# Moving a second attention's preparation from a block of its own into the attention's program

### What is the reference?

```python
x = x + _L0_ffn_ref(_L0_cond_ref(x, cond_2048, Wq, Wo), w_router, w_gate, w_up, w_down)
x = x + _L1_ffn_ref(_L1_cond_ref(x, cond_2048[:, None, :], W_emb, b_emb, g_norm, W_qkv, g_q, g_k, W_out), ...)

def _L1_cond_ref(x, emb, W_emb, b_emb, g_norm, W_qkv, g_q, g_k, W_out):   # 8 x 256 rows of 512, 16 heads
    scale_shift = emb @ W_emb + b_emb
    scale, shift = jnp.split(scale_shift, 2, axis=-1)
    xn = _rms_norm(x, g_norm) * (1.0 + scale) + shift
    q, k, v = heads of xn @ W_qkv
    q, k = _rms_norm(q, g_q), _rms_norm(k, g_k)
    attn = softmax(q k^T * d ** -0.5)
    o = attn @ v
    return o + o @ W_out
```

### Which lines change?

The separate block is gone. The conditions' vectors, x and the weights are loaded by the attention's own queue in another order: vectors, x of batch 0, both halves of `w_emb`, two thirds of `w_qkv`, the small vectors, the last third, x of the other batches, `w_out`. `w_emb` and the first weights have buffers in `XTh` and `XTl`, which are written only later. TensorE multiplies by the first half of `w_emb` before x of batch 0 is turned, and by the second after. The norm of batch 0 is computed by itself; the squares of the other batches, the split of `w_out` and their norms are a step `others` behind batch 0's preparation. VectorE splits the three parts of `w_qkv` between the modulation's vectors and batch 0's low parts (`modulate`). The semaphores of the first attention are cleared by POOL in the routed stage. The diff, cut:

```diff
-    walk([(m,) for m in pre + values], opening, b1=b0, b2=b0)
+    walk([(m,) for m in pre + values] + [("others",)], opening, b1=b0, b2=b0)
     walk([("nat", s) for s in range(c.slots)] + [("shift",)], opening, b1=b0)
+    walk([("all_set",)], opening, b2=b0)
     walk([(m,) for m in pre], opening, b2=b1)
     walk(head, opening, b0, b1)
...
+        sems = []
+        def sem(name):
+            sems.append(nc.alloc_semaphore(name=f"a0_{name}"))
+            return sems[-1]
+        a = Attention(nc, ctx, "a0", c, g.ident, sem)
...
+                nc.clear_and_free_semaphores(before)
...
-        p_in, p_act, p_dve, p_pe = sem("p_in"), sem("p_act"), sem("p_dve"), sem("p_pe")
-        q_in = [sem(f"q_in{i}") for i in range(6)]
...
-        with ExitStack() as setup:
...
-            with nc.Block() as block:
...
+        spare = [half[:, :, :].rearrange("p k s -> p (k s)").bitcast(F32)[:, 4 * i * T0:4 * (i + 1) * T0].rearrange("p (k f) -> p k f", k=KF)
+                 for half in (g.XTh, g.XTl) for i in range(2)]
+        emb = spare[0:2]
+        ws = spare[2:4] + [QK[:, :, :, :].rearrange("p a b f -> p (a b) f"),
+                           a.V[1][:, :, :, :].rearrange("p t h d -> p (t h d)").rearrange("p (k f) -> p k f", k=KF)]
+        high = [wqh[:, :, i * T0:(i + 1) * T0] for i in range(3)] + [woh[:, :, :]]
+        low = [wql[:, :, i * T0:(i + 1) * T0] for i in range(3)] + [wol[:, :, :]]
+        cn = a.CS[0:NB, 0:2, :].rearrange("b a f -> b (a f)")
+        vrow = a.CS[0:3 * KF, 2, 0:P]
+        condT, vec = sb("condT", [P, KF, NB], F32), sb("vec", [P, 3, KF], F32)
...
+                for k, buf in enumerate((a.B[0][96:97, :, :], a.B[1][96:97, :, :], a.V[0][:, :, :, :])):
+                    nc.gpsimd.memset(buf, 1.0).then_inc(ones_set, 1)
+                    pool.wait_ge(ones_set, k + 1)
                 rows(Batch(0, 0))
+                pool.wait_ge(w_lo, 4)
+                nc.gpsimd.memset(a.V[1][:, :, :, :], 1.0).then_inc(ones_set, 1)
+                pool.wait_ge(ones_set, 4)
                 rows(Batch(0, 1))
...
+                xrows = g.xd[0:NT * P, :].rearrange("(t p) f -> p t f", p=P)
+                def load_x(b):
+                    sp.dma_start(g.x1[:, 2 * b:2 * b + 2, :], xrows[:, 2 * b:2 * b + 2, :]).then_inc(x_in[b], 16)
+                def load_w(i, to, w):
+                    sp.dma_start(to, w.rearrange("(k p) f -> p k f", p=P)).then_inc(q_in[i], 16)
+                sp.dma_start(cn, cond).then_inc(p_in, 16)
+                sp.dma_start(vrow[0:2 * KF, :], b_emb.rearrange("(k p) -> k p", p=P)).then_inc(p_in, 16)
+                sp.dma_start(vrow[2 * KF:3 * KF, :], g_norm.rearrange("(k p) -> k p", p=P)).then_inc(p_in, 16)
+                load_x(0)
+                for i in range(2):
+                    load_w(4 + i, emb[i], w_emb[:, i * T0:(i + 1) * T0])
+                for i in range(2):
+                    load_w(i, ws[i], w_qkv[:, i * T0:(i + 1) * T0])
+                for j in range(4):
+                    for i, v in enumerate((g_q, g_k)):
+                        sp.dma_start(gcol[32 * j:32 * j + 32, i:i + 1], v.rearrange("(p a) -> p a", a=1)).then_inc(g_in, 16)
+                sp.dma_start(a.SEL[:, :, :], sel).then_inc(g_in, 16)
+                load_w(2, ws[2], w_qkv[:, 2 * T0:3 * T0])
+                for b in range(1, NB):
+                    load_x(b)
+                load_w(3, ws[3], w_out)
...
+                def emb_products(i):
+                    pe.wait_ge(q_in[4 + i], 16)
+                    for o in range(KF):
+                        for k in range(KF):
+                            mm = nc.tensor.matmul(a.bt[1][:, (i * KF + o) * NB:(i * KF + o + 1) * NB],
+                                                  emb[i][:, k, o * P:(o + 1) * P], condT[:, k, :],
+                                                  start=(k == 0), stop=(k == KF - 1))
+                    mm.then_inc(emb_made, 1)
+                pe.wait_ge(p_in, 16 * 3)
+                for k in range(KF):
+                    mm = nc.tensor.transpose(a.bt[0][:, k * NB:(k + 1) * NB], cn[:, k * P:(k + 1) * P], g.ident[0:NB, 0:NB])
+                mm = nc.tensor.transpose(a.bt[0][:, KF * NB:KF * NB + 3 * KF], vrow, g.ident[0:3 * KF, 0:3 * KF])
+                mm.then_inc(turned, 1)
+                pe.wait_ge(vec_set, 2)
+                emb_products(0)
...
+                def after_x(n, uses):
+                    x_turned(n, uses, 1)
+                    if n.first:
+                        emb_products(1)
                 def project(n, uses, t, j):
 
+                    if n.first and t == 0:
+                        pe.wait_ge(w_lo, j + 1)
...
+                             "all_set": lambda n: pe.wait_ge(w_lo, 4),
...
+                def squares(b):
+                    act.wait_ge(x_in[b], 16)
+                    for t in (2 * b, 2 * b + 1):
+                        if t >= 4:
+                            act.wait_ge(squared, t - 3)
+                        nc.scalar.activation(a.EX[t % 4][:, :], g.x1[:, t, :], ACT.Square,
+                                             accum_out=rstd[:, t:t + 1]).then_inc(squared, 1)
+                def w_split(i):
+                    act.wait_ge(q_in[i], 16)
+                    nc.scalar.activation(high[i], ws[i], ACT.Copy, scale=WS).then_inc(w_hi, 1)
+                def others(n):
+                    for b in range(1, NB):
+                        squares(b)
+                    w_split(3)
+                    act.wait_ge(var_set, 4)
+                    nc.scalar.activation(rstd[:, 2:NT], rstd[:, 2:NT], ACT.Sqrt).then_inc(rstd_set, 1)
+                squares(0)
+                act.wait_ge(var_set, 2)
+                nc.scalar.activation(rstd[:, 0:2], rstd[:, 0:2], ACT.Sqrt).then_inc(rstd_set, 1)
+                for i in range(3):
+                    w_split(i)
+                act.wait_ge(mod_step, 4)
...
+                def variance(t0, t1, k):
+                    dve.wait_ge(squared, t1)
+                    V.tensor_scalar(rstd[:, t0:t1], rstd[:, t0:t1], 1.0 / T0, EPS, ALU.mult, ALU.add).then_inc(var_set, 1)
+                    dve.wait_ge(var_set, k + 1)
+                    V.reciprocal(rstd[:, t0:t1], rstd[:, t0:t1]).then_inc(var_set, 1)
+                def w_split(i):
+                    dve.wait_ge(w_hi, i + 1)
+                    V.scalar_tensor_tensor(out=low[i], in0=ws[i], scalar=WS, in1=high[i],
+                                           op0=ALU.mult, op1=ALU.subtract).then_inc(w_lo, 1)
+                def others(n):
+                    w_split(3)
+                    variance(2, NT, 2)
+                def modulation():
+                    dve.wait_ge(emb_made, 2)
+                    ss = a.bt[1][:, 0:2 * KF * NB].rearrange("p (s k b) -> p s k b", s=2, k=KF)
+                    over = lambda ap: ap.unsqueeze(2).to_broadcast([P, KF, NB])
+                    V.tensor_tensor(sh[:, :, :], ss[:, 1, :, :], over(vec[:, 1, :]), ALU.add).then_inc(mod_step, 1)
+                    V.tensor_tensor(gs[:, :, :], ss[:, 0, :, :], over(vec[:, 0, :]), ALU.add).then_inc(mod_step, 1)
+                    dve.wait_ge(mod_step, 2)
+                    V.scalar_tensor_tensor(out=gs[:, :, :], in0=gs[:, :, :], scalar=1.0, in1=over(vec[:, 2, :]),
+                                           op0=ALU.add, op1=ALU.mult).then_inc(mod_step, 1)
+                    dve.wait_ge(g_in, 16 * 9)
+                    V.tensor_scalar(gcol[:, 0:1], gcol[:, 0:1], float(D ** -0.5), None, ALU.mult).then_inc(mod_step, 1)
+                    dve.wait_ge(mod_step, 4)
+                dve.wait_ge(turned, 1)
+                V.tensor_copy(condT[:, :, :], a.bt[0][:, 0:KF * NB].rearrange("p (k b) -> p k b", k=KF)).then_inc(vec_set, 1)
+                V.tensor_copy(vec[:, :, :], a.bt[0][:, KF * NB:KF * NB + 3 * KF].rearrange("p (s k) -> p s k", s=3)).then_inc(vec_set, 1)
+                dve.wait_ge(vec_set, 2)
+                variance(0, 2, 0)
...
+                    if isinstance(n.idx, int) and n.idx < 2:
+                        dve.wait_ge(rstd_set, n.idx + 1)
...
+                    if n.first and u == 0:
+                        modulation()
+                        for i in range(3):
+                            w_split(i)
+                        dve.wait_ge(ones_set, 3)
...
+                             "others": others, "all_set": lambda n: dve.wait_ge(ones_set, 4),
```

More of the change, by code:

```diff
@@ L116, with __init__ @@
 class Attention:
-    def __init__(self, nc, ctx, tag, core, ident):
+    def __init__(self, nc, ctx, tag, core, ident, sem):
         self.nc, self.c, self.ident = nc, core, ident
@@ L129, in __init__ @@
         ps = lambda name: ctx.enter_context(nc.psum_tensor(f"{tag}_{name}", [P, 512], F32))
-        sem = lambda name: ctx.enter_context(nc.semaphore(f"{tag}_{name}"))
         self.A = [sb(f"A{i}", [c.k_t, c.heads, c.n], c.dt) for i in range(2)]
@@ L376, in layer0_attention @@
     with ExitStack() as ctx:
-        a = Attention(nc, ctx, "a0", c, g.ident)
```

(50 more changed lines are left out.)

### What does the profiler show before the change?

How to read it: one execution, slowest core, us unless ns; L and a number is a source line. 1 busy time by engine, 2 the same in 40 slices (tenths; PEclk the granted TensorE clock), 3 DMA queues, 4 the chain that set the end, 5 groups by cost and what they waited for, 6 DMA issues and landing times. The chain is left out here.

```text
span 2156.0 us, 33026 instructions
## 1 busy us (share of the span) xinstructions
PE 1704.8 (79%) x10731; PEld 1011.0 (47%) x10731; DVE 1079.7 (50%) x2009; ACT 619.3 (29%) x1152; POOL 274.1 (13%) x343
## 2 busy tenths in 40 slices
PE   5788888883059999356787787795599999999998
PEld 1232323321036666132344444354477777777776
DVE  5455555543433333134455555553466665665665
ACT  0343333441332222221433434341321111111111
POOL 3111111101822222201111111000000000000000
PEclk7899999996579999756798998996699999999999
DMA  4122221102944444611111111114500000000000
GB/s 147 45 55 55 54 54 54 40 11 82 356 141 83 82 82 82 174 50 30 32 39 40 39 39 39 22 29 95 133 1 10 10 0 10 10 10 0 10 10 10
DMA packets 113345, 122.00 MB, mean 57 GB/s; under 512 B 40389, under 2 KB 79193, under 8 KB 113209
## 3 DMA queue, kind: packets, MB, share of 16 engines
q1 hardware_dynamic: 96872, 86.63, 14.2%
q0 software_dynamic: 15632, 34.30, 7.6%
q10 hardware_dynamic: 768, 0.13, 0.0%
HBM read 61.17 MB, written 29.96 MB: 42 GB/s over the span
## 5 line engine op out<-in xcount | busy, mean ns | idle before, releaser
L1770 ACT ACTIVATE d_SG<-d_bank 128x256 f32<-128x256 f32 x264 | 101.4, 384 | 380.6 <-PE d_bank L1707 301.6
L301 DVE TENSOR_REDUCE a_NM<-a_bn 128x1 f32<-128x512 f32 x256 | 163.3, 685 | 83.9 <-PE a_bn L215 80.6
L1805 DVE SCALAR_TENSOR_TENSOR d_HF<-d_bank,d_SG 128x256 f32<-128x256 f32 x264 | 112.2, 425 | 170.6 <-ACT d_SG L1770 152.3
L283 ACT ACTIVATE a_EX<-a_bt 128x512 f32<-128x512 f32 x256 | 143.9, 596 | 149.5 <-PE a_bt L234 149.1
L252 PE MATMUL a_bc<-a_EX,a_V 128*64 128x512 f32 x512 | 143.1, 638 | 0.0
L215 PE MATMUL a_bn<-a_B,a_A 97*128 97x512 f16 x256 | 99.4, 421 | 46.6 <-DVE a_NM L301 28.8
L1812 DVE TENSOR_TENSOR d_H_l<-d_HF,d_H_h 128x256 f16<-128x256 f32 x264 | 112.4, 426 | 9.0
L234 PE MATMUL a_bt<-a_A,a_B 98*128 98x512 f16 x256 | 91.7, 388 | 19.3 <-ACT a_EX L283 17.4
L301 DVE TENSOR_REDUCE c_NM<-c_bn 128x2 f32<-128x512 f32 x128 | 81.0, 681 | 44.9 <-PE c_bn L215 41.2
L864 PE MATMUL b_TX<-identh,R 128*128 128x128 f16 x312 | 24.2, 221 | 91.7 <-DVE b_wdl L1020 90.3
L215 PEld LDWEIGHTS a_bn<-a_B,a_A 97*128 97x128 f16 x256 | 22.6, 98 | 157.6 <-DVE a_NM L301 113.6
(11 more groups left out here) (346 smaller groups left out, 4013.6 us busy)
## 6 DMA issues: line engine op xcount, KB each, us to landing
R<-slot_rows SPq DMA_DIRECT2D x39, 264.0 KB, 2.7
b_stage<-in_L_ffn_w_gate SPq DMA_DIRECT2D x8, 704.0 KB, 7.4
b_stage<-in_L_ffn_w_up SPq DMA_DIRECT2D x8, 704.0 KB, 7.1
a_xb<-in_x SPq DMA_DIRECT2D x8, 512.0 KB, 3.6
a_A<-a_H SPq DMA_DIRECT2D x64, 64.0 KB, 2.9
a_B<-a_H POOLq DMA_DIRECT2D x64, 64.0 KB, 2.6
a_CT<-a_CS SPq DMA_DIRECT2D x32, 128.0 KB
b_stage<-in_L_ffn_w_down SPq DMA_DIRECT2D x8, 512.0 KB, 5.4
```

The source lines that it names most:

```text
L283: nc.scalar.activation(self.EX[s % 4][:, :], self.bt[s % 2][:, :], ACT.Exp).then_inc(self.exp_done, 1)
L301: self.nc.vector.tensor_reduce(self.NM[:, s * cols:(s + 1) * cols], self.bn[s % 2][:, :].rearrange("p (k n) -> p k n", k=cols), AX, ALU.ma ...
L1770: nc.scalar.activation(SG[k % 3][:, :], GU[(f + 3) % 4][:, 0:CH], ACT.Silu, scale=1.0 / WS).then_inc(silu, 1)
L1805: V.scalar_tensor_tensor(out=HF[:, :], in0=b[:, CH:2 * CH], scalar=1.0 / WS, in1=SG[k % 3][:, :], op0=ALU.mult, op1=ALU.mult).then_inc(mul ...
```

### How fast was the old version?

| what | value |
|---|---|
| median of 3 runs | 2156.58 us (2155.98 to 2329.12) |
| the profiled execution: its own time, its span | 2158.13 us, 2156.0 us |
| granted TensorE clock, share of full speed, mean | 0.89 |
| busy share PE, DVE, ACT, POOL | 79%, 50%, 29%, 13% |
| last instruction of the routed stage in the trace, on POOL | begins at 884.65 us |
| squares of the 16 tiles of x (L1132, ACT) | 906.71 to 916.43 us |
| splits of four weights, high part (L1137, ACT), four of 1.89 us | 916.52 to 923.81 us |
| splits of four weights, low part (L1165, DVE), four of about 2.29 us | 918.44 to 927.34 us |
| first step of the attention's program: x scaled (L1329, DVE) | 944.01 us |
| first two x steps: turned (L1222, PE); scaled and shifted (L1290, ACT) | 944.95 to 946.92; 946.19 to 949.95 us |

### What happened to the run time?

Faster: a run takes 1.2% less time than it did.

The changed kernel takes 2129.11 us (median of 4 runs, 2126.98 to 2132.22) against 2156.39 us before: ratio 0.9875, 95% interval 0.9856 to 0.9895, so 27 us or 1.25% less. One of the four runs of the kernel before was slow (2329.12 us); the ratio and its interval leave it out. The profiled execution took 2130.47 us, its span is 2129.0 us.

What follows compares the result with a forecast made beforehand. The prediction took the changed part to be bound by a chain of loads, TensorE alone and short steps that no single engine fills. Its terms, 2156.6 - 24.3 + 0.4, gave 2132.7, told as 2133 us, range 2124 to 2143.

Steps and rivals of the forecast that it cites:

- The products wait for buffers that the weight splits give back.: Before the change, products with w_emb start at 927.50 us, taking 7.00 and 6.97, though needing only conditions and w_emb.
- A chain that no single engine fills.: Where the change acts, the bound is a chain: loads, then TensorE alone, then a few short steps.
- The first projection starts at 926.5.: End of the preparation: first projection at about 926.5 us instead of 950.8, 24.3 us less.
- VectorE's three splits decide, not ScalarE's 4 us.: Behind the modulation's vectors (918 us): ScalarE needs 4 us, VectorE's three 2.29 us splits last until 925, then low parts.
- The moved step (14 squares, the split of w_out, the norms) gives back 0.4 us.: Behind batch 0's last q/k copy: moved work ends 13.4 us after it, at 989.6 against first maximum at 989.21.
- Pieces of x and the clearing of semaphores cost nothing.: Loading x in eight pieces and clearing semaphores on POOL cost nothing on the path.
- The whole sum: Whole kernel: 2156.6 - 24.3 + 0.4 = 2132.7 us, told as 2133 us, 1.1% less.
- The way to a slower kernel: TensorE's clock: one more fortieth of the span (54 us) of dense products at low level adds 27 us, about 2160.

### Why was the prediction right?

The forecast was 2133 us, between 2124 and 2143; 2129.11 us were measured.

**The main cause.** The kernel is 27 us shorter, and 26.2 of them are gained because the preparation of the second attention, a serial chain, takes 31.7 us from the first load's issue to the first projection instead of 57.9. The two runs of products with w_emb, 7 us each, no longer stand behind the weight splits but start as soon as w_emb lands, 7.6 us after the first issue instead of 34.6; and w_emb lands early because only the vectors and 0.5 MB of x are loaded ahead of it. Both are needed for the whole gain. With the products put back behind the splits the stretch was 44.8 us and the kernel 2143.9; with all 4 MB of x loaded ahead of w_emb it was 42.5 us and 2140.4.

**"The products wait for buffers that the weight splits give back."** Nearly right. In the kernel before:

```profile
920.76 0.37 SPq L1124 DMA_DIRECT2D c_QK<-in_L_cond_W_emb  x1
...
927.26 0.18 DVE L1168 COPY cs_condT<-c_pp 128x32 f32<-128x32 f32 x1
```

The first half of w_emb was issued only when the first split had given its buffer back, and it landed 5.1 us later, at 925.9. But TensorE started at 927.50, and what ended its wait was VectorE's copy of the turned conditions, which stood behind all four splits in VectorE's list. By this wait an own buffer for w_emb alone would have gained nothing, though no run tried it; that copy had to move ahead of the splits too, as it does in the changed kernel (897.52 us).

**How the 26.2 us add up**, from one measured kernel to the next:

| step | stretch us | gain us |
|---|---|---|
| before | 57.9 | |
| products early, in the old block (buffers, load order and copies together) | 47.6 | 10.3 |
| one program, vectors loaded first, x in eight loads, x turned between the products, VectorE's splits behind the modulation's vectors, the split of w_out moved behind batch 0 | 42.4 | 5.2 |
| other batches' norms moved behind batch 0 | 42.5 | -0.1 |
| 3.67 MB of x loaded behind w_emb and w_qkv | 31.7 | 10.8 |

The 5.2 us were measured together. Part of it can be read from traces. In the kernel before, 1.44 us lay between the block's last instruction (end 942.57) and the next block's first (944.01). In the kernel with the products early in the old block, 1.3 us went into one VectorE operation that ran beside a memset (last section). And x is now scaled and turned before the modulation's vectors are ready, where those steps stood behind them. The rest was not taken apart.

**"A chain that no single engine fills."** Right: the busy time of every engine is within about 3 us of before, and the stretch lost 26 us.

**"The first projection starts at 926.5."** It started at 926.43, and this exactness is partly luck. The forecast had 33.6 us from the first load; they were 31.7. The first load itself was issued 1.8 us later than before. The second profile of the changed kernel has it at 893.53, and the stretch again took 31.7. The missing 1.9 us are small terms: the products began 0.5 us sooner after the first issue, they and the turn between them took 15.4 us instead of 16, the vectors 0.7 instead of 1, and the splits with the low parts 8.0 instead of 8.5.

**"VectorE's three splits decide, not ScalarE's 4 us."** Right, and shown: with two of the splits moved ahead of the wait for the products, the stretch fell by 3.3 us to 28.5.

**"The moved step (14 squares, the split of w_out, the norms) gives back 0.4 us."** A term slightly mis-sized: it gave back nothing. The terms of the forecast themselves, 8.6 + 1.89 + 2.29 + 0.4, add up to 13.2 us behind the last q/k copy and not to the 13.4 written there, which would have been 0.2 us given back. Measured, the first maximum starts 12.96 us after that copy, where it was 12.97. With the moved squares out of the way it was 13.15, and there VectorE was idle before it: the loads that assemble the first batch's operands set the start. In the changed kernel VectorE goes from the norms to the first maximum without a gap, so the step fills that wait to about a tenth of a microsecond.

**"Pieces of x and the clearing of semaphores cost nothing."** No run has x in one piece and everything else as changed, but the path shows no cost: w_emb, which is issued behind the first piece, was there 0.5 us sooner than forecast. The clearing holds POOL for 0.4 us (its first instruction of the routed stage begins at 516.86, SyncE's at 516.44; before 515.67 and 515.66). Whether that reaches the end can't be told: the issue of the first load varied by 5 us among kernels with the same code ahead of it (889.5 to 894.7).

**The whole sum** was -23.9 us, measured -27. Between the two profiles the first load came 1.8 us later, the stretch was 26.2 us shorter, and what follows it was 2.6 us shorter (1205.2 to 1202.6), together -27.0. The forecast had 0, -24.3 and +0.4. So the 1.9 us in the stretch are a real difference. The 1.8 and the 2.6 are not: kernels with the same code differed by 5.2 us in the first load's issue and by 2.7 us behind the first projection, and the two nearly cancel. That the total came within 4 us of the forecast is in part this luck.

**The way to a slower kernel**, TensorE held at the lower clock for another fortieth of the span, did not occur: the mean granted clock was 0.898 after 0.89.

### What carries over to other kernels?

Where a stage is a serial chain of loads and short steps on different engines, list for each step what it really needs, give it a buffer that is free from the start, and load in the order in which the chain consumes; here products that stood behind the weight splits, through a reused buffer and through a copy late in another engine's list, cost 10 us, and 3.67 MB in the wrong place in the queue another 11. Work that is moved behind the first use costs nothing if it fits into a wait that is there anyway; measure that wait before moving. After such a change the chain ends somewhere else: read who releases the next step last, since the next 3 us lay in the order of two steps of one engine.

### What did the runs show of the hardware?

**A tiny operation can last as long as a memset on another engine.** In the changed kernel VectorE's scaling of 128x2 numbers took 0.87 us and that of two tiles of x 1.94; in the kernel that loads all of x and makes all norms first, the like operations (128x16 numbers and two tiles) took 0.17 and 0.88, after the memsets had ended. VectorE and then POOL in the changed kernel:

```profile
900.93 0.87 DVE L1331 TENSOR_SCALAR c_rstd<-c_rstd 128x2 f32<-128x2 f32 x1 [3.14 <-ACT c_EX L1258]
...
902.36 1.94 DVE L1368 TENSOR_SCALAR c_XX<-x,c_rstd 128x512 f32<-128x512 f32 x2 [0.36 <-ACT c_rstd L1274]
```

```profile
894.69 7.07 POOL L1119 MEMSET c_B<- 1x4096 f16 x2 [6.85 <-POOLq L775]
901.82 1.81 POOL L1119 MEMSET c_V<- 128x2048 f32 x1
```

Each long one overlaps a POOL memset and the first ends with it (901.80 and 901.76). In the kernel before with the products moved ahead of the splits, an operation on 128x16 lasted 1.50 us, from 931.17 to 932.67, beside a memset from 930.83 to 932.64. The Trainium skill says in "SBUF — State Buffer", section "Who interferes with whom", that VectorE's tensor_scalar can enter a mode that needs the port pair shared with GpSimd, and that whoever issues first keeps it for the whole instruction. These three cases agree with it. Two operations kept their time beside a memset: the split with two inputs its 2.29 us (925.05 in the kernel before, the memset from 925.26) and the reciprocal of 128x2 its 0.17 us (901.83 in the changed kernel). The wait cost the changed kernel nothing, since TensorE was with w_emb until 909.3 us.

**The clock did not rise during the products with w_emb.** TensorE was busy for 13.8 us without a gap in the kernel before, and 15.4 us in the changed one, and the granted clock stayed at 0.50, the level of 1.2 GHz. These products have float32 weights of 128x128 and 8 columns each, 0.218 us a piece. It rose to 2.4 GHz only in the first projections, after 12 slow ones before the change, 7 and 11 in the two profiles of the changed kernel and 14 with two of VectorE's splits moved ahead of the vectors. A slow one starts 0.43 us after the last, a fast one 0.215, so this moved up to 1.5 us between profiles.
